# A graph network's second norm: the bias as one bf16 product, and GpSimd adding x to the means

## The diff under test

The bias is loaded at the start into 96 partitions. VectorE splits it into three bf16 parts that sum to it; `bias_part` holds one part in each third of the partitions, and `one_each` has a one in the first row of each third, so that one bf16 product adds the three parts in PSUM. GpSimd, right behind its product for a block, adds x into the buffer from which VectorE takes the row sum; VectorE's `add_pooled` is gone. The load of the bias row behind layer 0 is gone too.

```diff
 # SyncE, at the start
+            sp.dma_start(bias3[:, :], hbias.partition_broadcast(3 * RELS)).then_inc(loaded_w, 16)
...
 # SyncE, before the second norm
             sp.wait_ge(hid_ready, ES)
-            sp.dma_start(bias_row.rearrange("o (t f) -> o t f", f=D),
-                         hbias.partition_broadcast(BT).rearrange("(o t) f -> o t f", o=1)).then_inc(bias_loaded, 16)
             sp.wait_ge(edge_centred, ES)
...
 # GpSimd, mean_of_messages
                 g.tensor_tensor(pooled[o][:, :, :], x_block(c),
                                 st[o][:, 6, :].rearrange("p (t o) -> p t o", o=1).broadcast_to([P, BT, D]),
                                 ALU.mult).then_inc(pooled_ready, 1)
+                pool.wait_ge(x_loaded[b], (uses + 1) * BLOCK)
+                wait(pool, x1_stored[b], uses * BLOCK)
+                pool.wait_ge(pooled_ready, c + 1)
+                g.tensor_tensor(x1b[b], xb[b], pooled[o][:, :, :], ALU.add).then_inc(x1_ready, 1)
...
 # TensorE, loop_block
                 wait(pe, loop_copied, c)
-                mm(p_out[:, :], ones32[0:1, :], bias_row, start=True, stop=False,
-                   skip_group_check=True)
+                mm(p_out[:, :].rearrange("p (t f) -> p t f", f=D), one_each[:, :],
+                   bias_part[:, :].rearrange("k (o f) -> k o f", o=1).broadcast_to([3 * RELS, BT, D]),
+                   start=True, stop=False, skip_group_check=True)
                 pe.wait_ge(h1_copied, c + 1)
...
 # VectorE, at the start
             prepare_weights()
+            def prepare_bias():
+                done(v.tensor_copy(bias3b[0][:, :], bias3[:, :]))
+                done(v.tensor_tensor(bias3r[:, :], bias3[:, :], bias3b[0][:, :], ALU.subtract))
+                done(v.tensor_copy(bias3b[1][:, :], bias3r[:, :]))
+                done(v.tensor_tensor(bias3[:, :], bias3r[:, :], bias3b[1][:, :], ALU.subtract))
+                done(v.tensor_copy(bias3b[2][:, :], bias3[:, :]))
+                for k in range(3):
+                    done(v.tensor_copy(bias_part[k * RELS:(k + 1) * RELS, :], bias3b[k][k * RELS:(k + 1) * RELS, :]))
+                v.tensor_scalar(one_each[:, :], relp[0:3 * RELS, 0:1].broadcast_to([3 * RELS, P]), 0.0, None,
+                                ALU.is_equal).then_inc(bias_ready, 1)
+            prepare_bias()
...
 # VectorE, norms
                 def body(c, b, uses):
                     o = b % 2
-                    if within(c + 1):
-                        add_pooled(c + 1, (b + 1) % 4, uses + (b + 1) // 4)
...
-            def add_pooled(c, b, uses):
-                dve.wait_ge(pooled_ready, c + 1)
-                dve.wait_ge(x_loaded[b], (uses + 1) * BLOCK)
-                wait(dve, x1_stored[b], uses * BLOCK)
-                v.tensor_tensor(x1b[b], xb[b], pooled[b % 2][:, :, :], ALU.add).then_inc(x1_ready, 1)
...
             invert(0, 0, 0)
             invert(1, 1, 0)
-            add_pooled(0, 0, 0)
             norms()
```

More of the change, by code:

```diff
@@ L159, in gnn_kernel @@
         msum, mrest = msg1
-        bias_row = rowsT[0:1, :]
         g_flat = [G[b][:, :, :].rearrange("p q e -> p (q e)") for b in range(2)]
@@ L204, in gnn_kernel @@
         loop2 = sb("loop2", [P, P])
+        bias3 = sb("bias3", [3 * RELS, D])
+        bias3r = sb("bias3r", [3 * RELS, D])
+        bias3b = [sb(f"bias3b{k}", [3 * RELS, D], BF16) for k in range(3)]
+        bias_part = sb("bias_part", [3 * RELS, D], BF16)
+        one_each = sb("one_of_each_third", [3 * RELS, P], BF16)
         p_tr = ps("p_tr")
@@ L276, in gnn_kernel @@
         edge_normed = sem("edge_normed")
-        bias_loaded = sem("bias_loaded")
+        bias_ready = sem("bias_ready")
         ends_ready = sem("tile_ends_ready")
@@ L437, in _ @@
             sp.dma_start(bgs[D:D + 1, :], bg.rearrange("(o f) -> o f", o=1)).then_inc(loaded_w, 16)
-            assert n + 3 == 12
+            sp.dma_start(bias3[:, :], hbias.partition_broadcast(3 * RELS)).then_inc(loaded_w, 16)
+            assert n + 4 == 13
             sp.wait_ge(padded, 2)
@@ L725, in _ @@
             tr = nc.tensor.transpose
-            pe.wait_ge(loaded_w, 12 * 16)
+            pe.wait_ge(loaded_w, 13 * 16)
             pe.wait_ge(made, 2)
@@ L877, in loop_block @@
                 m.then_inc(looped, 1)
-            pe.wait_ge(bias_loaded, 16)
+            pe.wait_ge(bias_ready, 1)
             over_blocks(pe, loop_block)
@@ L993, in prepare_weights @@
             def prepare_weights():
-                dve.wait_ge(loaded_w, 12 * 16)
+                dve.wait_ge(loaded_w, 13 * 16)
                 dve.wait_ge(w2_folded, 1)
```

## The computation

```python
h = relu(layernorm(x))                      # x: 50000 x 64, fp32
pooled = segment_sum(gated, src) / maximum(counts, 1)
x = x + pooled                              # layer 0
h = relu(layernorm(x))                      # the second norm
# layer 1, per node:
h1 = relu(agg @ W + h_bias + h @ loop_weight)
x = x + h1
```

## Where the time went without the edit

| what | value |
|---|---|
| median of 3 runs | 2809.17 us (2804.07 to 2812.74) |
| the profiled execution's own time | 2802.99 us |
| its span | 2801.2 us |
| busy over the span: PE, DVE, ACT, POOL | 2075.8, 1776.9, 1014.7, 1383.9 us |
| second norm, 1420 to 1560 us: GpSimd's mean (L559) | x30, 38.4 us, 1279 ns each |
| same stretch: bias product (L871), two pieces a block | x60, 52.6 us, 969 ns each |
| same stretch: granted TensorE clock in windows of 20 us | 0.50, 0.67, 0.73, 0.62, 0.79, 0.64, 0.50 |

### Profiler output for the unedited kernel

One profiled execution on the slowest core, in us unless ns is written; L12 is line 12 of the kernel. 1 busy time (PEld: TensorE's weight loads), 2 busy tenths in 40 slices (PEclk: granted clock), 3 DMA queues, 4 the chain that ended last, 5 costly groups with the idle time before them and its releaser, 6 DMA issues.

```text
span 2801.2 us, 72991 instructions
## 1 busy us (share of the span) xinstructions
PE 2075.8 (74%) x22421; PEld 1633.6 (58%) x22422; DVE 1776.9 (63%) x4178; ACT 1014.7 (36%) x1975; POOL 1383.9 (49%) x1341
## 2 busy tenths in 40 slices
PE   4566665347777777777688989999898888888880
PEld 1334443236666666656555567777777777777770
DVE  6989876247667776776678745555555555555545
ACT  1228875335555555555344422222212211111110
POOL 5678788766666667676122244433333333332300
PEclk9777776578889898898866679998889989888975
DMA  5222222271111111111155521111111111111119
GB/s 219 35 32 40 37 32 37 26 204 27 24 24 24 23 23 24 23 24 23 34 169 168 160 59 37 34 36 32 30 28 28 28 29 27 28 28 24 28 35 336
DMA packets 150472, 159.56 MB, mean 57 GB/s; under 512 B 41370, under 2 KB 117290, under 8 KB 150410
## 3 DMA queue, kind: packets, MB, share of 16 engines
q1 hardware_dynamic: 82632, 90.92, 10.4%
q0 software_dynamic: 52608, 42.08, 9.9%
q10 hardware_dynamic: 15170, 25.85, 2.4%
HBM read 103.83 MB, written 54.91 MB: 57 GB/s over the span
## 4 chain that ended last, share of the span: by engine, by line
PE 43%; DVE 17%; issue 16%; POOL 9%; DVEq 8%; DMA 5%; ACT 1%; SPq 0%; POOLq 0%; ACTq 0%
PE p_out L902 13%; PE p_sum L925 12%; PE p_sum L837 8%; POOL rows L527 4%; PE coefficients L893 4%; POOL message_sums L538 4%; DMA message_sums<-tile_sums,sum_rows 2%; DVEq L1314 2%; DVE edge_stats L1158 2%; DVE weighted L1324 2%; PE p_out L871 2%; PE p_out L875 1%; DVE edge_stats L1143 1%; DVEq L1393 1%; DVE node_table L1314 1%
## 5 line engine op out<-in xcount | busy, mean ns | idle before, releaser
L571 POOL DMA_INDIRECT rows<-h_rows,gather_rows x392 | 369.8, 943 | 690.7 <-PE p_tr L886 586.8
L527 POOL DMA_INDIRECT rows<-in_x,sorted_gather_rows x576 | 555.4, 964 | 248.6 <-issue 168.2
L837 PE MATMUL p_sum<-msg_hi,weighted 128*128 128x65 bf16 x2704 | 399.5, 215 | 176.6 <-DVE node_table L1314 115.8
L925 PE MATMUL p_sum<-msg_hi,same 128*128 128x64 bf16 x2344 | 362.7, 212 | 122.8 <-issue 83.3
L837 PEld LDWEIGHTS p_sum<-msg_hi,weighted 128*128 x2704 | 282.9, 105 | 213.2 <-issue 206.5
L902 PEld LDWEIGHTS p_out<-wpair,weighted 128*128 128x128 f32 x3136 | 390.5, 203 | 18.4 <-issue 5.5
L837 PE MATMUL p_sum<-msg_mid,weighted 128*128 128x64 bf16 x2704 | 400.0, 212 | 0.0
L837 PE MATMUL p_sum<-msg_lo,weighted 128*128 128x64 bf16 x2704 | 399.0, 208 | 0.0
L902 PE MATMUL p_out<-wpair,weighted 128*128 128x64 f32 x3136 | 384.9, 284 | 0.6 <-ACT msg_lo L710 0.6
L1387 DVE TENSOR_TENSOR weighted<-coefficients,hT 128x2048 f32<-128x2048 f32 x98 | 224.5, 2291 | 250.3 <-PE coefficients L893 250.3
L925 PE MATMUL p_sum<-msg_mid,same 128*128 128x64 bf16 x2344 | 361.1, 207 | 0.0
(11 more groups left out here) (204 smaller groups left out, 3816.4 us busy)
## 6 DMA issues: line engine op xcount, KB each, us to landing
segment_types<-in_edge_type SPq DMA_DIRECT2D x97, 192.0 KB, 2.9
message_sums<-weighted ACTq DMA_DIRECT2D x13, 980.0 KB, 15.8
node_table<-message_sums SPq DMA_DIRECT2D x6, 2080.0 KB
x_rows<-weighted SPq DMA_DIRECT2D x48, 256.0 KB
h_rows<-hb SPq DMA_DIRECT2D x48, 256.0 KB
weighted<-x_rows SPq DMA_DIRECT2D x48, 256.0 KB
out<-weighted ACTq DMA_DIRECT2D x48, 256.0 KB
rows<-in_x,sorted_gather_rows POOLq DMA_INDIRECT x576
```

What stands on the lines that cost most here:

```text
L527: pool.indirect_dma_start(out=rows[b][:, u, e, :], out_offset=None, in_=x[:, :], in_offset=bass.IndirectOffsetOnAxis(ap=place, axis=0)).th ...
L571: pool.indirect_dma_start(out=rows1[b][:, u, :], out_offset=None, in_=h1_dram[:, :], in_offset=bass.IndirectOffsetOnAxis(ap=gidx[:, 0, t:t ...
L837: m = mm(step_sum[:, ds(half, 1), r, 0:w].rearrange("p k w -> p (k w)"), hot[:, ds(half, 1), at:at + P].rearrange("p k n -> p (k n)"), par ...
L925: m = mm(step1[:, ds(half, 1), r, :].rearrange("p k w -> p (k w)"), hot1[:, ds(half, 1), at:at + P].rearrange("p k n -> p (k n)"), part[b] ...
```

## A guess before measuring

A second-norm block takes 3.1 us (VectorE, GpSimd) at the higher clock level, 3.9 at TensorE's lower, about 3.7 mixed. 48 turns times 0.92 us save 44 us, less up to 2 us preparation: 2767 us, range 2750 to 2786.

## Timing with the edit

Run time went down by 1.3%.

| | before | after |
|---|---|---|
| median, 4 runs each | 2806.99 us (2804.07 to 2812.74) | 2771.28 us (2757.49 to 2775.64) |
| ratio after / before | | 0.9865, 95% interval 0.9831 to 0.9899 |
| the profiled execution's own time | 2802.99 us | 2757.49 us |
| second norm, first to last row sum | 222.0 us | 186.8 us |
| one turn (that / 48) | 4.62 us | 3.89 us |

The kernel became 35.7 us faster by the medians, and the second norm of the profiled executions is 35.2 us shorter. The profiled execution of after is the fastest of its runs: it gains 45.5 us, of which 12.3 us lie behind the last row sum (1185.6 us from there to the end before, 1173.3 us after), nearly all of it in code that the change doesn't touch. The granted TensorE clock in a stretch of 1060 us there was 0.92, against 0.90 before. I don't count that part as an effect of the change.

What follows compares the result with a forecast made beforehand.

Steps and rivals of the forecast that it cites:

- both parts are needed: Second norm: TensorE's bias product paces at the lower clock level, VectorE's add and 0.93 us wait at the higher; both go.
- VectorE's turn: Second norm, row sum to row sum: 2.72 us without add or inversion, about 3.1 us a block with the inversion.
- about 3.0 us for GpSimd: Second norm: mean of 1.28 us and an add of like size, 2.6 us plus hand-overs, latency hidden.
- 3.9 us for TensorE at its lower level: TensorE's turn in the second norm at the lower clock level: 1.12 + 0.75 + 2.08 us.
- The way to a slower kernel that I had named: GpSimd's add takes 3.5 us, GpSimd paces blocks at about 5 us, kernel near 2829 us; slower had chance 0.02.
- the 44 forecast: Gain forecast for the second norm: 48 turns times 0.92 us are 44 us.
- the preparation of the bias: At the kernel's start: nine short VectorE operations, costing up to 2 us.
- The bias product: Second norm, TensorE: two fp32 pieces become one bf16 pass, a quarter, about 0.5 us at the lower clock level.

## Review

### Why the time was predicted rightly, and which term was wrong

**The main cause.** The kernel became 35.7 us faster because the second norm lost two holdups at once: TensorE's fp32 bias product, up to 2.07 us a block at TensorE's lower clock level, and VectorE's wait of 0.93 us for GpSimd's mean ahead of an add of 0.69 us. The stage, from the first row sum to the last, went from 222.0 to 186.8 us, 35.2 us less, as 48 turns of 4.62 us became 3.89 us. In it VectorE's idle time fell from 45.5 to 4.3 us. The time of 2771.28 us lies near the 2767 us forecast, within the range of 2750 to 2786.

**That both parts are needed was in the argument, and the runs show it.** With the bias product alone changed the stage took 216.0 us, as VectorE still waited about 1.0 us for GpSimd in each turn; with the add alone moved it took 203.9 us, as TensorE still held the others up with its fp32 product. 6.0 and 18.1 us are 24.1; both at once gave 35.2. Each part takes away a limit that hides some of the other's gain: the bias product was worth 6.0 us as the only change and 17.1 us on top of the moved add.

**The step that failed is VectorE's turn.** I forecast 3.1 us a block for VectorE and about 3.0 us for GpSimd, by adding up each engine's own instructions as if they could all run side by side, and 3.9 us for TensorE at its lower level; mixed, that gave 3.7 us. Measured were 3.89 us, and they are VectorE's, held by GpSimd. GpSimd's add took 1.27 us in 36 of 49 blocks, about as forecast; but while it ran, VectorE's mean subtraction stood still: 1.49 us on average from 1420 to 1560 us, and 1.75 us when caught, where it took 0.68 us before. In the 13 other blocks the add was the one held, up to 1.85 us. The move of the add freed 0.69 us of VectorE in each block and cost it 0.81 us in another instruction: over the stage VectorE was busy 176.5 us before and 182.5 us after. What VectorE won is only the wait. The way to a slower kernel that I had named, an add of 3.5 us on GpSimd beside a busy VectorE, had the collision, but put all of its cost on the add, which took 1.85 us at most.

**TensorE does not set the pace after the change.** With half of its loop products (block times loop weights) left out the stage took 186.5 us, 0.3 us less than with all, though its clock stayed at the lower level, 0.50. The 3.9 us that I gave TensorE there, and that VectorE in fact takes, agree by chance. So the total came out right partly through a number that stood for the wrong engine. The rest of the nearness is luck too: the stage gained 9 us less than the 44 forecast, but the forecast began from 2809.17 us, 2.2 us above the later median of the kernel before, and set 2 us aside for the preparation of the bias, whose cost to the kernel no run shows.

**The hold is GpSimd's add, and not the order in which things happen to fall.** With the add left out the subtraction was back at 0.68 us in all 49 blocks, and the stage fell to 137.5 us, 2.86 us a turn. With the add kept but made to wait until the subtraction was over, the subtraction again took 0.68 us, and in every block another instruction of VectorE was long, the scaling (up to 1.69 us in place of 0.69) or the first of the inversion (up to 1.23 us in place of 0.11); the stage stayed at 190.0 us. GpSimd's mean and add and VectorE's subtraction and scaling follow one another in both orders, and one after the other they take most of the turn. In one turn of that last run, 3.77 us from add start to add start, they are the add with 1.27 us, the scaling, which ends 0.54 us after it, the mean, which ends 0.90 us after that, and the subtraction with 0.68 us: 3.39 us in all, with gaps of 0.38 us between them. VectorE's two reductions a block run beside GpSimd in 0.68 us. In the kernel after, VectorE waited for the add's result only once, 2.4 us at the start of the norm: it is not short of data, but held inside its instructions.

The Trainium skill, page "SBUF — State Buffer", section "SBUF: two separate sides", says of the SBUF ports that VectorE and GpSimd share: "The shared pair is an exclusive lock, not a bandwidth split", taken for the whole instruction by a GpSimd instruction or by a VectorE instruction that runs in a mode with two ports or, against a GpSimd instruction that reads SBUF, has two inputs there, whichever starts first. The trace agrees that one waits for the whole of the other: a subtraction, whose inputs both lie in SBUF, ends 0.55 us after GpSimd's add. It can't show that the first to start wins: in two blocks the add's recorded start lies 0.05 and 0.03 us ahead of the subtraction's, and in the first the subtraction was held, in the second the add. The same page of the Trainium skill, section "Who interferes with whom", says that `tensor_reduce` on this chip never contends; the reductions of 0.68 us beside GpSimd's mean bear that out.

**The trace before had shown it.** These are lines of its timeline: start, duration, engine, operation.

```profile
1469.93 1.04 POOL L559 TENSOR_TENSOR segment_nodes<-node_table,st 128x512 f32<-128x512 f32 x1 [3.28 <-DVE st L1087]
1469.95 1.57 DVE L1047 SCALAR_TENSOR_TENSOR hb<-cen,st 128x512 f32<-128x512 f32 x1 [0.21 <-issue]
...
1474.29 0.69 DVE L1047 SCALAR_TENSOR_TENSOR hb<-cen,st 128x512 f32<-128x512 f32 x1
```

VectorE's scaling took 0.69 us at one block and 1.57 us at another, beside GpSimd's mean from 1469.93 to 1470.97 us; 10 of the 49 scalings took 1.31 to 1.57 us. The prediction makes nothing of them. An instruction whose duration doubles just when another engine is busy is a sign that it is held by that engine; the run without the add and the one with the delayed add then showed it.

**The smaller terms.** The bias product became 0.64 us at the lower clock level and 0.38 to 0.43 us at the higher, where I had taken 0.5 us for the lower. VectorE by itself needs 2.86 us a turn, as the run without the add shows, where I had taken 3.1. The preparation of the bias at the start takes VectorE from 13.57 to 15.51 us of the trace, 1.9 us, as forecast. Whether it lengthens the kernel can't be read: the second norm began at 1393.6 us before and 1395.6 us after, but at 1392.4 us with the bias alone changed, which has the preparation too, and at 1396.0 us with the add alone, which has not.

**What stays open.** What follows the last row sum took between 1173.3 and 1204.1 us in these profiles with nearly the same code, longest where TensorE's clock was lowest (0.89 against 0.92). That scatter, 31 us between single runs, is nearly as large as the change's gain; its cause is open. The runs show that the two engines' instructions wait for one another; no run here isolates what they share.

### What to carry to other kernels

Before moving an elementwise instruction from VectorE to GpSimd, add up the times of both engines' large instructions with two SBUF inputs as one queue, and let only the reductions run beside them: here GpSimd's mean (1.04 us when nothing holds it) and add (1.27) and VectorE's subtraction (0.68) and scaling (0.69) make a queue of 3.7 us for a turn of 3.89, while VectorE alone needs 2.86 us and GpSimd's two together 2.3. Look in the trace before for VectorE instructions that have two durations, and see what GpSimd did in the long ones. Where two engines take turns at being the limit, test the parts of a change together: alone each shows only what the other limit leaves.

### What the runs showed of the hardware

VectorE's first instruction of the inversion has 8 elements a partition and a single tensor as its input. Alone it takes 0.11 us; it took 1.09 us beside GpSimd's add in the run with the delayed add, and 1.24 us at the start of the norm in the kernel after, where it ended 0.03 us behind GpSimd's add: a small instruction is held as long as a large one. Reciprocals of the same size took 0.20 us beside GpSimd's add.

TensorE's granted clock in the second norm was 0.64 before and 0.71 after. With half of the loop products, in the same 187 us, it was 0.50; with all of them in 137.5 us, a turn of 2.86 us, it was 0.96. In these two runs less work for TensorE in the same time came with the lower level, and the same work in less time with the higher.
